# A two-layer graph attention network on one core: where the first layer's messages are kept, and when TensorE makes them

## Chip, cores, metric
One core of a Trainium2 chip. The metric is the device time of one launch, in microseconds (us), lower is better; differences of about 0.2% can be told from no change.

## What is computed
A graph of 6250 nodes with 128 features and 206,250 edges, sorted by destination. Two attention layers, each on the normalised nodes, each added to its input. The first layer has 4 heads of 32 channels and 64 attributes per edge:

```python
h = maximum(layernorm(x), 0)
xl, xr, ee = h @ Wl + bl, h @ Wr + br, edge_attr @ We        # per head: 4 x 32
msg = xl[src] + xr[dst] + ee
score = einsum('ehc,hc->eh', leaky_relu(msg, 0.2), att)
alpha = softmax of score over the edges of one destination
out = segment_sum(alpha * xl[src], dst) + bias_out           # then graph norm, relu, x + ...
```

The second layer (8 heads of 16) has no edge attributes and its score is a sum of one number of the source and one of the destination. Every node also has an edge to itself, which the stages between and behind the edge loops add.

The kernel splits the leaky relu: leaky(m) = 0.2 m + 0.8 max(m, 0). The linear part of a score is a linear function of the message's parts, so each head carries a 33rd column with it. The score is then the sum of 32 values 0.8 att max(m, 0) and that column.

## The kernel before
`program` runs in order: `prepare` (normalise, tables of xl and xr, 0 to about 102 us), `edges` for the first layer, `middle`, `edges` for the second layer, `merge`. The change is in `edges`, in the parts under `if edge` (first layer only); its code for the second layer stays.

**Tiling.** Edges are taken in 538 groups of 384 (three tiles of 128), nodes in 49 windows of 128. A step pairs a group with a window; there are 590 steps in 118 batches of five (`NG`); a group that spans two windows has two steps. `b`, `c` and `cc` are a batch, the one before it and the one before that: `b` makes scores, `c` runs a segmented maximum over them, `cc` is summed.

**GpSimd** gathers: per group three indirect DMAs of 128 rows of 132 floats each into `rows`, a ring of 16 groups in SBUF (L670). The offsets come from `src_k` in SBUF. `land` (L676) signals a group, after the next one's gathers are issued. A slot is free when `weigh_rows` (L1080) has used it.

**SP** loads a step's attributes twice, turned (`attrT`, 5 buffers, after `msg_made` of the step five before) and plain (`val`).

**ScalarE**, per step: the one-hot matrix of destinations in two operations (L740 three times, L747), the copy of its transposed form from PSUM (`keep_turned`, L758), and `relu` (L763).

**TensorE**, per step and in this order: `messages` (L840 and L842: attributes by We, and transposed one-hot by xr, 12 passes into one PSUM bank of a ring of three), `turn_hot` (L817), `sums` (L882, one-hot by weighted values), and in turns q = 0 to 3 of a batch the small products of the maximum: `turn_scores` (L852) at the start of q = 1, `turn_ends`, `turn_inits`, `turn_tops` at the ends of q = 1, 2, 3.

**VectorE**, per step (turn n): `add_rows` of step n+1 (L953: messages in PSUM + gathered rows -> `mes` in SBUF), `add_sums` of step n-10 (L1092, PSUM + SBUF), `weigh` of n (L960, SBUF by SBUF, 396 wide with the linear column), `reduce` of n (L966), one or two `weigh_rows` (L1080: rows in SBUF by probabilities in PSUM), and between them the scans and small operations of the maximum (L994 to L1059). `add_rows` waits in L951 to L953 for `msg_made`, for the landed rows and for `scored` of three steps before.

`relu` lies between `add_rows` and `weigh`; VectorE runs `add_rows` one step ahead so that ScalarE has time for it. All orders are written out by hand; the engines meet by semaphores alone: `msg_made` (TensorE), `msg_added`, `weighted`, `scored` (VectorE), `relu_made` (ScalarE). The names in the profile carry `gatv_` in the first layer and `gat_` in the second.

Of the kernel before, what the change touches and what calls it, by code (L numbers as in the profile page):

```python
# [28 lines left out]
P = 128  # L29
# [45 lines left out]
def bc(ap, *shape):  # L75

    return ap.to_broadcast(list(shape))
# [474 lines left out]
def edges(nc, kit, io, t, lay):  # L552
# [11 lines left out]
    with ExitStack() as ctx:  # L564
# [18 lines left out]
        hotT = [sb(f"hotT{i}", [P, GS * P], F32 if edge else BF16) for i in range(RING)]  # L583
        if edge:
            attrT = [sb(f"attrT{i}", [P, GE]) for i in range(NG)]
            mes = [sb(f"mes{i}", [P, GS * H, R]) for i in range(RING)]
        else:

            parts = sb("parts", [P, WINDOWS, 3, H], BF16)
            rest = sb("rest", [P, 2, WINDOWS, H])  # L590
            split = sem("split")
# [28 lines left out]
        if edge:  # L620
            attrs_in = [sem(f"attrs_in{i}") for i in range(NG)]
            vals_in = [sem(f"vals_in{i}") for i in range(RING)]
            relu_made, weighted, padded = sem("relu_made"), sem("weighted"), sem("padded")
        else:
            joined = sem("joined")
        turned, scanned, ends_made = sem("turned"), sem("scanned"), sem("ends_made")
# [90 lines left out]
        def _(act):  # L717
# [39 lines left out]
                    act.activation(hot0[b.slot][:, :], hotT_ps[:, 0:1], ACT.Copy)  # L757
                act.activation(hotT[step_slot(b, q)][:, :], hotT_ps[:, 0:GS * P], ACT.Copy).then_inc(hotT_made, 1)  # L758

            def relu(b, q):  # L760
                act.wait_ge(msg_added, b.no * NG + q + 1)
                part = mes[step_slot(b, q)][:, :, 0:C]
                act.activation(part, part, ACT.Relu).then_inc(relu_made, 1)  # L763

            def probabilities(c):
                act.wait_ge(dif_made, c.no + 1)
                if c.some_before:
# [13 lines left out]
            def batch(b):  # L781
                c = behind(b, 1)
                if b.after(2).exists():
                    stage(b.after(2))
                if c:
                    chain_resets(c)
                for q in range(NG):
                    later(b, q, 4, off_nodes)
                    later(b, q, 3, keep_turned)
                    later(b, q, 4, one_hot)  # L790
                    if edge:
                        later(b, q, 1, relu)
                    if q == 3 and c:
                        probabilities(c)
                        factor(c)
# [4 lines left out]
            for q in range(4):  # L800
                off_nodes(FIRST, q)
                one_hot(FIRST, q)
                if q < 3:
                    keep_turned(FIRST, q)
            if edge:
                relu(FIRST, 0)
            run(act, batch, 1)

        @block.tensor
        def _(pe):  # L810
# [9 lines left out]
            def messages(b, q):  # L820
# [4 lines left out]
                if edge:  # L825
                    pe.wait_ge(attrs_in[q], (b.no + 1) * 16)
                    if b.some_before or q >= RING:
                        pe.wait_ge(msg_added, g + 1 - RING)
                elif q == 0 and b.reuses:
                    pe.wait_ge(msg_added, b.no - RING + 1)  # L830
                if edge:
# [58 lines left out]
            def batch(b):  # L890
                c, cc = behind(b, 1), behind(b, 2)
                for q in range(NG):
                    if c and q == 1:
                        turn_scores(c)
                    later(b, q, 2, messages)
                    later(b, q, 3, turn_hot)
                    if cc:
                        sums(cc, q)
                    if c and q in (1, 2, 3):
                        (turn_ends, turn_inits, turn_tops)[q - 1](c)  # L900

            if edge:
                pe.wait_ge(prepared, PREPARED)
# [10 lines left out]
        def _(dve):  # L914
            dve.memset(t.acc[:, :], 0.0).then_inc(prepared, 1)
            if edge:
                for u in range(NG):
                    dve.memset(attrT[u][DE:P, :], 0.0).then_inc(padded, 1)
                dve.wait_ge(padded, NG)
                for u in range(NG):  # L920
                    dve.memset(attrT[u][DE:DE + 1, :], 1.0).then_inc(prepared, 1)  # L921
            dve.wait_ge(prepared, PREPARED)
            if not edge:
                table = lay.dst_table[:, :].rearrange("p (w h) -> p w h", h=H)
# [20 lines left out]
            def add_rows(b, q):  # L945

                g = b.no * NG + q
                need = needed(g)
                dve.wait_ge(msg_made, g + 1)
                dve.wait_ge(landed, need)  # L950
                if b.some_before or q >= RING:  # L951
                    dve.wait_ge(scored, g + 1 - RING)
                dve.tensor_tensor(mes[step_slot(b, q)][:, :, :].rearrange("p a r -> p (a r)"), msg[step_slot(b, q)][:, 0:GS * RW],  # L953
                                  rows_of(need), ALU.add).then_inc(msg_added, 1)

            def weigh(b, q):

                dve.wait_ge(relu_made, b.no * NG + q + 1)
                part = mes[step_slot(b, q)][:, :, :].rearrange("p (g h) r -> p g (h r)", g=GS)
                dve.tensor_tensor(part, part, bc(t.att08[:, :, :].rearrange("p h r -> p (h r)").unsqueeze(1), P, GS, RW), ALU.mult).then_inc(weighted, 1)  # L960

            def reduce(b, q):
                dve.wait_ge(weighted, b.no * NG + q + 1)
                if b.reuses and q == 0:
                    dve.wait_ge(dif_made, b.no - RING + 1)
                dve.tensor_reduce(score[b.slot][:, :, q * GS:(q + 1) * GS].rearrange("p h g -> p g h"),  # L966
                                  mes[step_slot(b, q)][:, :, :].rearrange("p (g h) r -> p g h r", h=H), AX, ALU.add).then_inc(scored, 1)

            def scores_gat(b):

# [958 lines left out]
```

## Time and profile before

| | us |
|---|---|
| median of three runs (lowest, highest) | 4499.5 (4490.5, 4499.9) |
| the profiled execution | 4501.1 |
| its span in the profile | 4499.4 |
| busy: TensorE | 3338.0 |
| VectorE | 3216.5 |
| GpSimd | 3178.7 |
| ScalarE | 2912.4 |

The profile is of one execution. "Busy" leaves out waits, register operations and the issuing of DMAs; the idle time of a group of instructions is what the engine spent idle just before them, with the engine that ended it. "issue" stands for idle time that the profile puts down to no other engine. First-layer loop: about 102 to 2213 us; second-layer loop: about 2360 to 4390.

### The profile page before, as it was taken

The numbers are of one execution on the slowest core, as the hardware profiler recorded it, in microseconds if no ns is written. First come the engines' busy times: TensorE is split into PE (matmuls) and PEld (weight loads), VectorE is DVE, ScalarE is ACT, GpSimd is POOL, SyncE is SP. The second block draws the span as 40 slices with busy tenths as digits, with TensorE's granted clock in tenths as the row PEclk, the third lists the DMA queues.
The fourth block names the chain that finished last, engine by engine and source line by source line (L and its number), as shares of the span: only waits on it lengthen the run. The fifth ranks groups of instructions, "written<-read, shape, count | busy, mean of one in ns | idle before, by whom it ended". The sixth has DMA issues, their size and how long they took to land. (4 is left out here: it accounts for less than half of the span.)

```text
span 4499.4 us, 104400 instructions
## 1 busy us (share of the span) xinstructions
PE 3338.0 (74%) x22476; PEld 2893.3 (64%) x22477; DVE 3216.5 (71%) x9860; ACT 2912.4 (65%) x8454; POOL 3178.7 (71%) x3294
## 2 busy tenths in 40 slices
PE   5889998998999998999835666666666666666662
PEld 3788887888888887888734555555555555555541
DVE  4788888888888888888765656555556555565557
ACT  3877777777777777777356656666656666666660
POOL 1777777777777777777417777777777777777771
PEclk8999999999999999999866878777778777777775
DMA  4444444444444444444332222222222222222223
GB/s 100 113 109 111 112 111 108 113 110 110 111 110 112 110 109 112 111 110 113 74 85 60 60 59 60 60 59 59 60 59 60 59 60 59 60 60 60 59 59 90
DMA packets 456705, 384.06 MB, mean 85 GB/s; under 512 B 308419, under 2 KB 401318, under 8 KB 456458
## 3 DMA queue, kind: packets, MB, share of 16 engines
q0 software_dynamic: 106256, 232.59, 23.0%
q1 hardware_dynamic: 349482, 146.10, 13.2%
q10 hardware_dynamic: 720, 3.21, 0.2%
q14 instruction: 230, 1.88, 0.1%
q8 instruction: 17, 0.28, 0.0%
HBM read 367.45 MB, written 14.15 MB: 85 GB/s over the span
## 5 line engine op out<-in xcount | busy, mean ns | idle before, releaser
L670 POOL DMA_INDIRECT gatv_rows<-table,src_k x1614 | 1579.5, 979 | 492.9 <-issue 458.8
L670 POOL DMA_INDIRECT gat_rows<-table,src_k x1614 | 1531.9, 949 | 492.9 <-issue 466.1
L840 PE MATMUL gatv_msg<-we,gatv_attrT 128*128 128x132 f32 x3540 | 744.6, 292 | 108.4 <-ACT gatv_hotT L758 70.2
L882 PE MATMUL gatv_agg<-gatv_val,gatv_hot 128*128 128x201 f32 x3540 | 709.2, 336 | 7.4 <-DVE acc L1092 6.3
L882 PE MATMUL gat_agg<-gat_val,gat_hot 128*128 128x144 f32 x3540 | 692.7, 345 | 1.6 <-DVE acc L1092 1.6
L842 PE MATMUL gatv_msg<-xr,gatv_hotT 128*128 x3540 | 691.6, 277 | 0.0
L840 PEld LDWEIGHTS gatv_msg<-we,gatv_attrT 128*128 128x128 f32 x3540 | 536.7, 190 | 193.5 <-ACT gatv_hotT L758 88.2
L758 ACT ACTIVATE gat_hotT<-gat_hotT_ps 128x384 bf16<-128x384 f32 x590 | 283.6, 481 | 561.8 <-PE gat_hotT_ps L817 559.5
L882 PEld LDWEIGHTS gat_agg<-gat_val,gat_hot 128*128 128x128 f32 x3540 | 624.7, 245 | 5.5 <-issue 2.3
L740 ACT ACTIVATE gat_hot<-iota,gat_place 128x128 f32<-128x128 f32 x1770 | 577.5, 390 | 70.0 <-PE gat_agg L882 59.0
L763 ACT ACTIVATE gatv_mes<-gatv_mes 128x384 f32<-128x384 f32 x590 | 308.2, 522 | 474.9 <-DVE gatv_mes L953 451.5
L882 PEld LDWEIGHTS gatv_agg<-gatv_val,gatv_hot 128*128 128x128 f32 x3540 | 585.8, 192 | 15.0 <-issue 13.8
L740 ACT ACTIVATE gatv_hot<-iota,gatv_place 128x128 f32<-128x128 f32 x1770 | 574.6, 387 | 17.3 <-DVE gatv_attrT L921 14.4
L842 PEld LDWEIGHTS gatv_msg<-xr,gatv_hotT 128*128 128x128 f32 x3540 | 539.2, 191 | 0.0
L953 DVE TENSOR_TENSOR gatv_mes<-gatv_msg,gatv_rows 128x396 f32<-128x396 f32 x590 | 333.6, 565 | 265.8 <-issue 191.0
L817 PE MATMUL gat_hotT_ps<-ident,gat_hot 128*128 128x128 f32 x1770 | 401.9, 349 | 50.0 <-DVE gat_parts L926 23.5
L982 DVE TENSOR_TENSOR gat_raw<-gat_raw,gat_rows 128x24 f32<-128x24 f32 x590 | 118.1, 200 | 434.5 <-POOLq L676 251.1
L852 PE MATMUL gat_mx<-ident,gat_score 128*120 128x128 f32 x118 | 49.1, 416 | 500.1 <-DVE gat_score L987 500.1
L1092 DVE TENSOR_TENSOR acc<-gat_agg,acc 128x144 f32 x590 | 181.4, 308 | 291.7 <-PE gat_agg L882 274.1
L747 ACT ACTIVATE gat_hot<-gat_hot,ones 128x384 f32<-128x384 f32 x590 | 357.7, 606 | 0.1
L747 ACT ACTIVATE gatv_hot<-gatv_hot,ones 128x384 f32<-128x384 f32 x590 | 356.9, 605 | 0.1
L852 PEld LDWEIGHTS gat_mx<-ident,gat_score 128*120 128x120 f32 x118 | 20.0, 169 | 523.6 <-issue 523.6
(269 smaller groups left out, 6025.2 us busy)
## 6 DMA issues: line engine op xcount, KB each, us to landing
gatv_attrT<-in_attrT SPq DMA_DIRECT2D x590, 96.0 KB
gatv_val<-in_attr SPq DMA_DIRECT2D x590, 96.0 KB
gatv_rows<-table,src_k POOLq DMA_INDIRECT x1614
gat_rows<-table,src_k POOLq DMA_INDIRECT x1614
gat_res<-resets_r SPq DMA_DIRECT2D x118, 60.5 KB
gatv_res<-resets_r SPq DMA_DIRECT2D x118, 30.2 KB
gatm_own<-table POOLq DMA_DIRECT2D x7, 476.0 KB, 4.3
m_own<-table SPq DMA_DIRECT2D x7, 462.0 KB, 7.2
```

The lines of the kernel that those rows point to most:

```text
L670: pool.indirect_dma_start(rows[:, at:at + RW], None, lay.table, bass.IndirectOffsetOnAxis(t.src_k[:, group * GS + j:group * GS + j + 1], 0 ...
L740: ins = act.activation(hot[b.slot][:, s, :], t.iota[:, :], ACT.Abs, bias=place[b.slot][:, s:s + 1])
L747: act.activation(part, part, ACT.Relu, scale=-1.0, bias=t.ones[:, 0:1]).then_inc(hot_made, 1)
L758: act.activation(hotT[step_slot(b, q)][:, :], hotT_ps[:, 0:GS * P], ACT.Copy).then_inc(hotT_made, 1)
L763: act.activation(part, part, ACT.Relu).then_inc(relu_made, 1)
L817: ins = pe.transpose(hotT_ps[:, j * P:(j + 1) * P], hot[b.slot][:, q * GS + j, :], t.ident[:, :])
L840: pe.matmul(out, attrT[q][:, j * P:(j + 1) * P], t.we[:, :, :].rearrange("k h r -> k (h r)"), start=True, stop=False)
L842: ins = pe.matmul(out, turned_hot[:, j * P:(j + 1) * P], dst, start=False, stop=True)
L882: ins = pe.matmul(agg[q % 2][:, 0:VW], hot[c.slot][:, s, :], val[c.slot][:, s, :], start=j == 0, stop=j == GS - 1)
L953: dve.tensor_tensor(mes[step_slot(b, q)][:, :, :].rearrange("p a r -> p (a r)"), msg[step_slot(b, q)][:, 0:GS * RW], rows_of(need), ALU.ad ...
L982: dve.tensor_tensor(part, part, rows_of(need).rearrange("p (g h r) -> p g h r", h=H, r=R)[:, :, :, C], ALU.add).then_inc(joined, 1)
L1092: dve.tensor_tensor(a, agg[q % 2][:, 0:VW], a, ALU.add).then_inc(added, 1)
```

## The change
In the first layer `add_rows` writes its sum back into the PSUM bank of the messages; the SBUF tiles `mes` go. `relu` on ScalarE goes, and `weigh` does both: one `scalar_tensor_tensor` on VectorE, max with 0 and then times the weights, on the 32 channels of each head, in place in PSUM. The weights are spread once to 384 columns (`wide_att`) in SBUF. `reduce` reads PSUM. As the bank is now in use until the scores are made, `messages` waits for `scored` and no longer for `msg_added`. And in TensorE's turn `messages` stands last, behind `sums`, the small products and `turn_hot`.

```diff
@@ tiles and semaphores
-            mes = [sb(f"mes{i}", [P, GS * H, R]) for i in range(RING)]
+            wide_att = sb("wide_att", [P, GS * H, C])
...
-            relu_made, weighted, padded = sem("relu_made"), sem("weighted"), sem("padded")
+            spread_att, weighted, padded = sem("spread_att"), sem("weighted"), sem("padded")
@@ ScalarE
-            def relu(b, q):
-                act.wait_ge(msg_added, b.no * NG + q + 1)
-                part = mes[step_slot(b, q)][:, :, 0:C]
-                act.activation(part, part, ACT.Relu).then_inc(relu_made, 1)
...
-                    if edge:
-                        later(b, q, 1, relu)
...
-            if edge:
-                relu(FIRST, 0)
@@ TensorE
                     if b.some_before or q >= RING:
-                        pe.wait_ge(msg_added, g + 1 - RING)
+                        pe.wait_ge(scored, g + 1 - RING)
...
-                    later(b, q, 2, messages)
-                    later(b, q, 3, turn_hot)
+                    if not edge:
+                        later(b, q, 2, messages)
+                        later(b, q, 3, turn_hot)
                     if cc:
                         sums(cc, q)
                     if c and q in (1, 2, 3):
                         (turn_ends, turn_inits, turn_tops)[q - 1](c)
+                    if edge:
+                        later(b, q, 3, turn_hot)
+                        later(b, q, 2, messages)
@@ VectorE
+                dve.tensor_copy(wide_att[:, :, :].rearrange("p (g h) c -> p g h c", h=H),
+                                bc(t.att08[:, :, 0:C].unsqueeze(1), P, GS, H, C)).then_inc(spread_att, 1)
+                dve.wait_ge(spread_att, 1)
...
-                if b.some_before or q >= RING:
-                    dve.wait_ge(scored, g + 1 - RING)
-                dve.tensor_tensor(mes[step_slot(b, q)][:, :, :].rearrange("p a r -> p (a r)"), msg[step_slot(b, q)][:, 0:GS * RW],
-                                  rows_of(need), ALU.add).then_inc(msg_added, 1)
+                part = msg[step_slot(b, q)][:, 0:GS * RW]
+                dve.tensor_tensor(part, part, rows_of(need), ALU.add).then_inc(msg_added, 1)
...
-                dve.wait_ge(relu_made, b.no * NG + q + 1)
-                part = mes[step_slot(b, q)][:, :, :].rearrange("p (g h) r -> p g (h r)", g=GS)
-                dve.tensor_tensor(part, part, bc(t.att08[:, :, :].rearrange("p h r -> p (h r)").unsqueeze(1), P, GS, RW), ALU.mult).then_inc(weighted, 1)
+                dve.wait_ge(msg_added, b.no * NG + q + 1)
+                part = messages_of(b, q)[:, :, 0:C]
+                dve.scalar_tensor_tensor(part, part, 0.0, wide_att[:, :, :], ALU.max, ALU.mult).then_inc(weighted, 1)
...
-                                  mes[step_slot(b, q)][:, :, :].rearrange("p (g h) r -> p g h r", h=H), AX, ALU.add).then_inc(scored, 1)
+                                  messages_of(b, q).rearrange("p (g h) r -> p g h r", h=H), AX, ALU.add).then_inc(scored, 1)
```

## Rows read from the trace of the kernel before

**Rows 1.** Three stretches: length, busy PE, PEld, DVE, ACT, POOL (instructions), PEclk, DMA, GB/s.
```profile
102.00:2175.00 2073.00, 1864.82 (x13418) 1665.87 (x13418) 1767.47 (x5116) 1512.26 (x4344) 1579.97 (x1620) 0.99 0.47 111
2175.00:2213.00 38.00, 29.28 (x152) 25.23 (x152) 28.98 (x89) 8.51 (x26) 0.00 (x0) 0.87 0.06 6
2364.00:4389.00 2025.00, 1280.06 (x8157) 1072.05 (x8158) 1190.43 (x4186) 1279.09 (x3768) 1531.29 (x1614) 0.77 0.27 60
```

**Rows 2.** Costliest groups of the page: busy us, mean ns | idle us before <-releaser.
```profile
L670 POOL DMA_INDIRECT gatv_rows<-table,src_k x1614 | 1579.5, 979 | 492.9 <-issue 458.8
L670 POOL DMA_INDIRECT gat_rows<-table,src_k x1614 | 1531.9, 949 | 492.9 <-issue 466.1
```

**Rows 3.** Timeline, 1019 to 1026 us: start us, us, engine line op [idle <-releaser].
```profile
1019.03 0.37 DVE L1092 TENSOR_TENSOR acc<-gatv_agg,acc 128x201 f32 x1
1019.11 0.94 POOL L670 DMA_INDIRECT gatv_rows<-table,src_k  x1 [0.30 <-issue]
...
1020.14 0.53 DVE L960 TENSOR_TENSOR gatv_mes<-gatv_mes,att 128x396 f32<-128x396 f32 x1
1020.36 1.14 POOL L670 DMA_INDIRECT gatv_rows<-table,src_k  x1 [0.30 <-issue]
...
1024.19 0.54 DVE L960 TENSOR_TENSOR gatv_mes<-gatv_mes,att 128x396 f32<-128x396 f32 x1
1024.30 1.25 POOL L670 DMA_INDIRECT gatv_rows<-table,src_k  x1 [0.30 <-issue]
1024.65 0.27 DVE L1049 TENSOR_TENSOR gatv_top<-gatv_fwd,gatv_bwd 60x128 f32<-60x128 f32 x1
```

**Rows 4.** Source view of line L670: duration ns min/median/max; idle until.
```profile
L670 POOL DMA_INDIRECT gatv_rows<-table,src_k x1614: 939/945/1645, 102.7 to 2173.9; - x180
L670 POOL DMA_INDIRECT gat_rows<-table,src_k x1614: 940/944/1337, 2363.4 to 4387.1; - x180
...
  DVE gatv_val L1080: 5.5, 18
```

**Rows 5.** Groups by line and form in 102 to 2175 us, columns as rows 2.
```profile
L953 DVE TENSOR_TENSOR gatv_mes<-gatv_msg,gatv_rows 128x396 f32<-128x396 f32 x585 | 330.8, 565 | 262.8 <-issue 188.0 <-POOLq L676 51.4 <-PE gatv_msg L842 15.8
L960 DVE TENSOR_TENSOR gatv_mes<-gatv_mes,att 128x396 f32<-128x396 f32 x584 | 323.0, 553 | 3.2 <-ACT gatv_mes L763 3.2
L966 DVE TENSOR_REDUCE gatv_score<-gatv_mes 128x12 f32<-128x396 f32 x584 | 321.7, 551 | 4.2
L1080 DVE TENSOR_TENSOR gatv_val<-gatv_rows,gatv_prob 128x384 f32<-128x384 f32 x575 | 310.7, 540 | 0.8 <-ACT gatv_prob L769 0.8
L763 ACT ACTIVATE gatv_mes<-gatv_mes 128x384 f32<-128x384 f32 x585 | 305.6, 522 | 465.6 <-DVE gatv_mes L953 442.2 <-issue 19.3
```

**Rows 6.** Source view of line L952, VectorE's sequencer: wait ns min/median/max.
```profile
L952 DVEq EVENT_SEMAPHORE  x587: 49/564/3339, 131.6 to 2192.1; - x196
```

**Rows 7.** VectorE's groups by form elsewhere in the kernel, columns as rows 2.
```profile
L974 DVE TENSOR_REDUCE gat_raw<-gat_msg 128x120 f32<-128x360 f32 x118 | 61.9, 524 | 13.3 <-PE gat_msg L844 13.0 <-issue 0.3
...
L359 DVE SCALAR_TENSOR_TENSOR stage<-out,std,bias 128x132 f32<-128x132 f32 x49 | 16.8, 354 | 25.2 <-PE out L476 23.2
...
L368 DVE SCALAR_TENSOR_TENSOR keyx<-inside,node 128x384 f32<-128x384 f32 x5 | 2.8, 559 | 0.2
...
L1459 DVE TENSOR_TENSOR m_mes<-m_bank,m_mes 128x132 f32<-128x132 f32 x7 | 2.0, 284 | 0.0
```

**Rows 8.** Timeline, 1013 to 1017 us, TensorE and VectorE at a batch's end.
```profile
1013.11 0.55 DVE L966 TENSOR_REDUCE gatv_score<-gatv_mes 128x12 f32<-128x396 f32 x1
...
1014.52 0.49 PE L840 MATMUL gatv_msg<-we,gatv_attrT 128*128 128x132 f32 x2 [0.44 <-ACT gatv_hotT L758]
...
1015.90 0.40 DVE L994 TENSOR_TENSOR_SCAN gatv_fwd<-gatv_res,gatv_mx 60x128 f32<-60x128 f32 x1
1015.97 0.49 PE L817 MATMUL gatv_hotT_ps<-ident,gatv_hot 128*128 128x128 f32 x3
...
1016.30 1.19 PE L882 MATMUL gatv_agg<-gatv_val,gatv_hot 128*128 128x201 f32 x6
```

More of the change, by code:

```diff
@@ L950, in add_rows, with messages_of @@
                 dve.wait_ge(landed, need)
-                if b.some_before or q >= RING:
-                    dve.wait_ge(scored, g + 1 - RING)
-                dve.tensor_tensor(mes[step_slot(b, q)][:, :, :].rearrange("p a r -> p (a r)"), msg[step_slot(b, q)][:, 0:GS * RW],
-                                  rows_of(need), ALU.add).then_inc(msg_added, 1)
+                part = msg[step_slot(b, q)][:, 0:GS * RW]
+                dve.tensor_tensor(part, part, rows_of(need), ALU.add).then_inc(msg_added, 1)
+            def messages_of(b, q):
+                return msg[step_slot(b, q)][:, 0:GS * RW].rearrange("p (a r) -> p a r", r=R)
             def weigh(b, q):
-                dve.wait_ge(relu_made, b.no * NG + q + 1)
-                part = mes[step_slot(b, q)][:, :, :].rearrange("p (g h) r -> p g (h r)", g=GS)
-                dve.tensor_tensor(part, part, bc(t.att08[:, :, :].rearrange("p h r -> p (h r)").unsqueeze(1), P, GS, RW), ALU.mult).then_inc(weighted, 1)
+                dve.wait_ge(msg_added, b.no * NG + q + 1)
+                part = messages_of(b, q)[:, :, 0:C]
+                dve.scalar_tensor_tensor(part, part, 0.0, wide_att[:, :, :], ALU.max, ALU.mult).then_inc(weighted, 1)
             def reduce(b, q):
```

## Prediction
> **What bounds the kernel now.** I read the busy time by stage first [rows 1]. The first layer's edge loop (102 to 2175 us) is 2073 us long, and no engine is full: TensorE (PE) is busy for 1864.8 us, VectorE (DVE) 1767.5, GpSimd (POOL) 1580.0, ScalarE (ACT) 1512.3. So busy shares don't name the bound, and I looked at which engine is never kept waiting by another. That is GpSimd. It issues 1614 gathers of table rows, three for each group of 384 edges, with 1579.5 us in them and 492.9 us between them [rows 2], together 2072.4 us: the whole stage. The 492.9 us is 0.305 us per gather, and the gathers of the second layer have the same 492.9 us; single gaps are 0.30 us [rows 3], so this is the cost of issuing, not waiting. VectorE is named as the releaser of a gather 18 times for 5.5 us [rows 4], again 0.3 us each. Nothing holds GpSimd up; it runs at its own pace.
>
> The other side of the same coin is VectorE. Its largest idle time is 262.8 us before `add_rows` (L953), for 585 of them [rows 5]; the page calls most of it "issue", but 51.4 us are put down to POOLq L676, the signal that a group's rows have landed, and VectorE's sequencer sits in the wait of L952 for 564 ns at the median, 587 times [rows 6]. VectorE waits at the head of a step for the gathered rows. Without that wait its step would be (2073 - 262.8)/590 = 3.07 us, while the stage gives it 3.51. Slack: 262.8/590 = 0.445 us per step. TensorE has (2073 - 1864.8)/118 = 1.76 us of slack per batch of five steps.
>
> What sets GpSimd's pace is then the length of a gather, and this differs between the layers: 979 ns on average in the first, 949 in the second [rows 2], though the median is nearly the same, 945 and 944 [rows 4]. A minority is long, up to 1.645 us. The timeline shows which [rows 3]. The gather at 1019.11 runs beside `add_sums` (L1092, one input in PSUM) and takes 0.94. The gather at 1020.36 begins while `weigh` (L960) runs, and takes 1.14. The gather at 1024.30 begins inside another L960, which is followed at once by L1049, and takes 1.25. L960 and L1049 read both their inputs from SBUF. Four operations of a step are about as long, L953, L966, L1080 and L960, but L960 alone has two SBUF inputs, and it is absent from the second layer. My reading: a gather that meets L960 stands until VectorE is through.
>
> The Trainium skill, page SBUF — State Buffer, section "Who interferes with whom", says that an operation with two SBUF inputs contends with a GpSimd instruction that reads SBUF, one with at most one SBUF input does not; the trace agrees [rows 3]. The same section infers that tensor_tensor cannot stall the making of descriptors. By that the extra 30 ns would not be L960's, and removing it would give 0; this is rival 3 below.
>
> **The change, part by part.**
> 1. `weigh` becomes max with 0 and a product, in place in PSUM, with the spread weights from SBUF: one SBUF input instead of two. By my reading the long gathers go. Two bounds: if the first layer's gathers become like the second layer's, 1579.5 - 1531.9 = 47.6 us are gained [rows 2]; if every gather takes its median, (979 - 945) x 1614 = 54.9 us [rows 2, 4]. The nearer row is the second layer's, where L1023, L1029, L1049, L1071 remain as they will here; but there L1023 and L1029 are adjacent, here `weigh` will part them. I take 50.
> 2. VectorE's own time. `weigh`: 553 ns before. An operation on 384 elements with one PSUM and one SBUF input takes 540 (L1080) [rows 5]; the fused form takes 559 on 384 elements from SBUF (L368), and with a PSUM input it took 354 on 132 where a plain sum of that size took 284, 70 ns more [rows 7]. So 540 to 540 + 70 = 610; I take 560. `reduce` now reads PSUM: the second layer's, 360 elements in 524 (L974) [rows 7], scaled by 36 elements at 1.04 ns (the slope from 132 elements, L1459, 284 [rows 7], to 396, L953, 565 [rows 5], is 1.06) gives about 562, against 551. `add_rows` reads the same and writes PSUM; no row has VectorE writing PSUM. Bounds: no dearer than now (565), or, should a read and a write of one bank share its rate, twice the 396 elements' streaming, +0.43 us. I take no change, as nearly all PSUM rows stream at 1.04 to 1.06 ns an element. A gain is excluded: none of rows 5 and 7 streams faster than about 1.04 ns an element. Sum: +0.02 us per step, inside the slack of 0.445, cost nothing. This cover shrinks by 50/590 = 0.085 to 0.36.
> 3. ACT loses `relu`: 305.6 us and its wait of 465.6 [rows 5]. ScalarE isn't on the path; worth 0. The hand-over from L953 through L763 to L960 goes too; L960 waited for it 3.2 us in all, worth 0 to 3. The SBUF copy `mes` and its wait on `scored` go: 0.
> 4. The spread weights: one copy of 384 elements ahead of the loop, about 0.5 us (L1080's size), while GpSimd is already gathering: 0.
> 5. TensorE. `messages` (M) of step n+2 now comes last in turn n, behind the sums (S), the small scan products and the turning of the one-hots (H). It waits for `scored` of step n-1, the end of VectorE's turn n-1, instead of `msg_added`. Queued behind it are the next turn's S and, after the last step of a batch, the transposition of scores (L852), for which VectorE's scan (L994) waits. M takes 1014.52 to 1015.97 = 1.45 us, H 0.33, S 1.19 [rows 8]. M of n+2 may start at the end of reduce n-1 and is needed at the add_rows of turn n+1, a whole turn (3.4 us) plus a weigh_rows (0.54) later: 2.5 us to spare. The tight place is the batch's end. Now the scan starts 2.24 us after the reduce (1013.66 to 1015.90 [rows 8]), because VectorE has other work first. After the change TensorE does M (1.45), L852 (about H's 0.33) and two hand-overs of about 0.2 to 0.4 each in that time: 2.1 to 2.5 us. At worst VectorE stands 0.3 us per batch, against 5 x 0.36 = 1.8 us of its slack: 0. Behind L852, S (1.19) now stands before the turning of the ends, with two scans (0.40 each) to be finished; a stall there is at most some tenths of the 1.34 us per batch that TensorE keeps. M no longer follows its one-hots within a turn, so its waits for L758 mostly go; TensorE isn't the bound: 0.
> 6. SP's loads of attributes follow `msg_made` and are five steps ahead, 17 us; M moves about 2 us later: 0. GpSimd's queue isn't moved past anything.
> 7. The tail (2175 to 2213 us, no gathers) has VectorE 29.0 us busy of 38 [rows 1], with the same length of operations: -2 to +2, take 0. The second layer has no edit.
>
> Sum: 50 us off the profiled execution. It took 4501.1 us (span 4499.4); so 4451. The median of the runs, 4499.5, is 1.6 lower: forecast 4450 us. What is late next is still GpSimd: 1614 x (0.948 + 0.305) = 2022 us.
>
> **The rivals.**
> Rival 1, slower: VectorE becomes the bound through PSUM writes. The place is `add_rows` and `weigh`, both now reading and writing one bank. From +0.36 us per step on they decide; from +0.445 on the kernel is slower. If both stream at half rate, the extra is 396 x 1.04 + 384 x 1.04 = 0.81 us: 590 x (3.07 + 0.81) = 2289 us for the stage, +216, 4716 us. One of them at half rate: 590 x 3.48 = 2053, -20, 4480 us. For it: no row shows such a write. Against: reads from PSUM cost nothing extra in any row. Chance 0.05 for both, 0.05 for one.
> Rival 2, slower: TensorE's order. If M's wait on `scored` serialises TensorE and VectorE, each batch pays; up to 1.34 us it is hidden, and over 1.76 us it is slower. With M, S and both hand-overs in series once per batch, 3.0 us: +1.3 x 118 = 150 us, 4650. Against: the 2.5 us to spare in part 5. Chance 0.03.
> Rival 3, no change: the long gathers have another cause than L960's second input (or the new form holds gathers as well): about 4500 us. For it: the rule inferred above, and that L1049 is involved in the worst. Against: the second layer, which has L1049 too, and 949 ns. Chance 0.07.
> Rival 4: gain over 58 us, because gathers also speed up otherwise: 0.03.
>
> **How the numbers follow.** The forecast's case, 43 to 57 us gained, has 0.77: 4443 to 4457 us, widened by the 9 us over which the three runs spread, 4438 to 4462. The range goes on to rival 1's milder half: 4438 to 4482. Within 0.2% (about 9 us, what a measurement of this kernel can tell from no change) is rival 3, 0.07; slower are rival 1 in full and rival 2, 0.08; the rest, 0.85, is faster. What the range leaves out: rival 1 in full, rivals 2, 3 and 4, together 0.18.
>
> **What would show it.** Right: gathers of the first layer at 945 to 949 ns on average, few over 1 us; the stage about 2023 us; L953 still preceded by VectorE's largest idle time, about 0.36 us per step; the new `weigh` near 560 ns, `reduce` near 560; no `relu`. Rival 1: L953 or `weigh` near 1 us, and gathers released by L1080. Rival 2: long waits of L840 on L966, or of L994 on L852. Rival 3: gathers still at 979. The forecast is wrong above all if something other than GpSimd becomes the last to be ready within the next 50 us of the stage.

## The result

The changed kernel takes 4451.6 us (median of four runs, 4450.8 to 4458.5) against 4496.5 for the kernel before: a ratio of 0.9907, 95% interval 0.9895 to 0.9920. The forecast was 4450. The profiled executions are 4458.5 and 4501.1 us, 42.7 apart; the profiled one is the longest of the four of after, the other three lie between 4450.8 and 4451.7.

Busy time by stage, as in [rows 1]: the loop, the tail, the second layer's loop; columns as there.

```profile
102.00:2130.00 2028.00, 1865.19 (x13397) 1670.11 (x13398) 1761.36 (x5116) 1248.02 (x3757) 1531.98 (x1620) 0.99 0.48 113
2130.00:2170.00 40.00, 29.43 (x175) 25.67 (x174) 32.08 (x95) 6.89 (x24) 0.45 (x2) 0.96 0.12 24
2320.00:4345.00 2025.00, 1281.48 (x8160) 1071.90 (x8161) 1189.06 (x4186) 1278.99 (x3768) 1532.13 (x1612) 0.77 0.27 59
```

The first loop is shorter by what GpSimd is busy for less: 1580.0 - 1532.0 = 48 us. TensorE and VectorE do the same work in less time, ScalarE is rid of 264 us, and the experiment that gives them back (e4, e9) shows that this is worth nothing that can be told. The page's two rows for the gathers, which answer to [rows 2] (busy us, mean ns, idle us before), come first; those of the source view of line L670 (duration ns min/median/max), which answer to [rows 4], second:

```profile
L670 POOL DMA_INDIRECT gat_rows<-table,src_k x1614 | 1534.3, 951 | 491.9 <-issue 462.4
L670 POOL DMA_INDIRECT gatv_rows<-table,src_k x1614 | 1531.5, 949 | 493.4 <-issue 469.0
```
```profile
L670 POOL DMA_INDIRECT gatv_rows<-table,src_k x1614: 941/947/1123, 105.5 to 2129.2; - x180
L670 POOL DMA_INDIRECT gat_rows<-table,src_k x1614: 941/947/1336, 2317.2 to 4342.3; - x180
```

The first layer's gathers went from 979 to 949 ns on average and the longest from 1645 to 1123 ns. The second layer's stayed (949 and 951 ns). From the first gather's start to the last one's end are 2024.7 us, before 2072.1. That is -47.4; the rest of the 42.7 is made of small differences in stages that the edit doesn't touch: the first gather starts 2.7 us later in this execution, the way from the first loop to the second is 1.6 shorter, the second loop 1.4 and the end 2.2 longer.

VectorE's groups in the first loop (102 to 2130 us), to be read beside [rows 5]:

```profile
L950 DVE TENSOR_TENSOR gatv_msg<-gatv_msg,gatv_rows 128x396 f32<-128x396 f32 x585 | 335.4, 573 | 211.5 <-POOLq L676 161.7 <-issue 26.2 <-PE gatv_msg L833 19.0
L965 DVE TENSOR_REDUCE gatv_score<-gatv_msg 128x12 f32<-128x396 f32 x583 | 324.6, 557 | 4.2
L959 DVE SCALAR_TENSOR_TENSOR gatv_msg<-gatv_msg,gatv_wide_att 128x384 f32<-128x384 f32 x584 | 318.6, 546 | 0.1
```

All three operations on PSUM cost what they cost on SBUF: `add_rows` 573 ns (565 before), `weigh` 546 (553), `reduce` 557 (551). VectorE still waits for landed rows at the head of each step, 211.5/590 = 0.36 us, and now the profile names the signal, POOLq L676, for most of it. GpSimd is the bound as before; it only runs faster.

In the timeline `weigh` (L959) lies beside gathers, and they keep their 0.94 to 0.95 us:

```profile
1015.69 0.95 POOL L670 DMA_INDIRECT gatv_rows<-table,src_k  x1 [0.30 <-issue]
1015.77 0.56 DVE L959 SCALAR_TENSOR_TENSOR gatv_msg<-gatv_msg,gatv_wide_att 128x384 f32<-128x384 f32 x1
...
1019.38 0.53 DVE L959 SCALAR_TENSOR_TENSOR gatv_msg<-gatv_msg,gatv_wide_att 128x384 f32<-128x384 f32 x1
1019.44 0.95 POOL L670 DMA_INDIRECT gatv_rows<-table,src_k  x1 [0.30 <-issue]
```

In [rows 3] a gather that began 0.11 us after L960 took 1.25; here one that begins 0.06 us after L959 takes 0.95. (The one at 1015.69 was already running when L959 began.)

A count over all 1614 gathers of the first layer in the two traces says the same without a choice of examples. Each gather is put down to the VectorE operation that was running when it began (to the earlier one where two overlap). "Long" is over 0.96 us, "extra" what the long ones take beyond the median.

| gather begins inside | before: gathers, long, extra us | after: gathers, long, extra us |
|---|---|---|
| `weigh` (L960; L959) | 153, 115, 17.7 | 170, 14, 1.3 |
| the chain's scan, directly ahead of `weigh` in its step (L1023; L1022) | 30, 29, 13.1 | 44, 20, 2.4 |
| the second forward scan, two operations ahead of `weigh` (L994; L993) | 68, 59, 19.2 | 31, 0, 0 |
| anything else or nothing | 1363, 25, 5.4 | 1369, 16, 1.1 |
| all | 1614, 228, 55.4 | 1614, 50, 4.8 |

Before, 115 of the 153 gathers that begin inside `weigh` are long, and 111 of the 115 end 0.81 to 0.83 us behind its end: so do the two of [rows 3], at 1021.50 and 1025.55, with L960's ends at 1020.67 and 1024.73. L1049 had no part in the second. Of 146 that begin inside `add_rows` (L953, PSUM and SBUF into SBUF) and 206 inside `reduce` (L966, one SBUF input) none is long. The 59 of the third line end 0.09 to 0.10 us behind the end of the L960 that follows, which starts 0.3 to 0.7 us after them. After the change, with the same scan, none of the gathers that begin in it is long, so these too go with L960; how it reaches a gather that had already begun stays open.

### The profile page after: what moved, and what is told of

It is laid out like the page before. It is cut to its first block and busy times, and to the rows that moved or that the text cites. A ratio compares the mean times of both kernels' runs of the same rounds, so it can differ in the third digit from the quotient of the medians.

```text
span 4456.8 us, 103736 instructions
## 1 busy us (share of the span) xinstructions
PE 3347.1 (75%) x22476; PEld 2904.4 (65%) x22477; DVE 3212.1 (72%) x9861; ACT 2645.2 (59%) x7864; POOL 3133.2 (70%) x3294
## 3 DMA queue, kind: packets, MB, share of 16 engines
q1 hardware_dynamic: 349482, 146.10, 13.1%
## 5 line engine op out<-in xcount | busy, mean ns | idle before, releaser
L670 POOL DMA_INDIRECT gat_rows<-table,src_k x1614 | 1534.3, 951 | 491.9 <-issue 462.4
L670 POOL DMA_INDIRECT gatv_rows<-table,src_k x1614 | 1531.5, 949 | 493.4 <-issue 469.0
L831 PE MATMUL gatv_msg<-we,gatv_attrT 128*128 128x132 f32 x3540 | 721.2, 286 | 19.8 <-issue 6.5
L758 ACT ACTIVATE gatv_hotT<-gatv_hotT_ps 128x384 f32<-128x384 f32 x590 | 288.9, 490 | 433.2 <-PE gatv_hotT_ps L808 413.5
L950 DVE TENSOR_TENSOR gatv_msg<-gatv_msg,gatv_rows 128x396 f32<-128x396 f32 x590 | 338.2, 573 | 214.0 <-POOLq L676 164.2
L843 PE MATMUL gat_mx<-ident,gat_score 128*120 128x128 f32 x118 | 49.6, 420 | 500.5 <-DVE gat_score L986 500.5
L843 PEld LDWEIGHTS gat_mx<-ident,gat_score 128*120 128x120 f32 x118 | 20.0, 170 | 524.3 <-issue 524.3
```

The costliest lines, as they stand in the source:

```text
L670: pool.indirect_dma_start(rows[:, at:at + RW], None, lay.table, bass.IndirectOffsetOnAxis(t.src_k[:, group * GS + j:group * GS + j + 1], 0 ...
L831: pe.matmul(out, attrT[q][:, j * P:(j + 1) * P], t.we[:, :, :].rearrange("k h r -> k (h r)"), start=True, stop=False)
L843: pe.transpose(mx[0:HG, 0:P], score[c.slot][:, :, :].rearrange("p h g -> p (h g)"), t.ident[:, :]).then_inc(turned, 1)
L950: dve.tensor_tensor(part, part, rows_of(need), ALU.add).then_inc(msg_added, 1)
```

## The experiments

The change has three parts that can be had one by one: TensorE's order, relu's removal from ScalarE, and the messages in PSUM. The theory is that the third alone brings the gain, through the gathers. Four kernels take the change apart, three put the suspected cause where the change never was, two measure VectorE's slack, and one tries to shorten the second layer's long gathers.

### The new order alone (e1_order_only)

```diff
--- the kernel before
-                    later(b, q, 2, messages)
-                    later(b, q, 3, turn_hot)
+                    if not edge:
+                        later(b, q, 2, messages)
+                        later(b, q, 3, turn_hot)
                     if cc:
                         sums(cc, q)
...
+                    if edge:
+                        later(b, q, 3, turn_hot)
+                        later(b, q, 2, messages)
```

> The kernel before with TensorE's new order alone: in the first layer the messages come last in the turn and the sums first; they still wait for msg_added, and relu, the SBUF messages and the two-SBUF-input product stay. Theory (GpSimd's gathers set the pace, and the product with two SBUF inputs lengthens them): gathers of the first layer stay at 979 ns, time 4497 +- 8 us. Rival (the new order brought the gain): 4452 us.

Measured: 4508.1 us, ratio 1.0031 (1.0019 to 1.0044). The page's row:

```profile
L670 POOL DMA_INDIRECT gatv_rows<-table,src_k x1614 | 1589.1, 985 | 491.8 <-issue 454.6
```

The order brings nothing by itself; it costs 13 us, a little beyond what the theory allowed. 9.6 us are in the gathers of the profiled executions (1589.1 against 1579.5), which are 7.9 us apart as a whole. GpSimd is still the bound. That the steps of VectorE now fall otherwise against the gathers, so that L960 meets more of them, fits the count: 242 gathers are long, with 65.9 us beyond the median, against 228 and 55.4 before. Of these 10.5 us more, 7.6 are in gathers that begin inside the chain's scan directly ahead of `weigh` (40 long and 20.7 us, against 29 and 13.1), and 3.2 in those that begin inside `weigh`.

### The change without the order (e2_old_order)

```diff
--- the changed kernel
-                    if not edge:
-                        later(b, q, 2, messages)
-                        later(b, q, 3, turn_hot)
+                    later(b, q, 2, messages)
+                    later(b, q, 3, turn_hot)
...
-                    if edge:
-                        later(b, q, 3, turn_hot)
-                        later(b, q, 2, messages)
```

> The changed kernel with the old order in TensorE's turn: messages first, then turned one-hots, then sums; they wait for scored. Theory: messages can't start before VectorE's reduce of the turn before, and the sums that VectorE adds second in its turn stand 3.0 us behind that (M 1.45 + H 0.33 + S 1.19), while VectorE reaches add_sums after weigh_rows and add_rows, 0.54 + 0.57 = 1.1 us. It stands about 1.9 us per step: a step of 3.07 + 1.9 = 5.0 us, stage 2930 us, time about 5350 us, with VectorE's idle time before add_sums and gathers released by weigh_rows. If the order is worth nothing: 4452.

Measured: 6451.0 us, ratio 1.435. The place is the expected one, the size is not. VectorE's groups in 1000 to 2000 us, 146 steps, and then the timeline of one of them:

```profile
L1087 DVE TENSOR_TENSOR acc<-gatv_agg,acc 128x201 f32 x146 | 53.8, 368 | 550.9 <-PE gatv_agg L873 550.9
```
```profile
1499.95 0.65 PE L831 MATMUL gatv_msg<-we,gatv_attrT 128*128 128x132 f32 x2
...
1501.71 0.85 PE L808 MATMUL gatv_hotT_ps<-ident,gatv_hot 128*128 128x128 f32 x3
1502.35 2.22 PE L873 MATMUL gatv_agg<-gatv_val,gatv_hot 128*128 128x201 f32 x6
...
1504.72 0.37 DVE L1087 TENSOR_TENSOR acc<-gatv_agg,acc 128x201 f32 x1 [5.24 <-PE gatv_agg L873]
...
1506.51 0.49 PE L831 MATMUL gatv_msg<-we,gatv_attrT 128*128 128x132 f32 x2 [1.64 <-DVE gatv_score L961]
```

A step takes 1000/146 = 6.85 us. VectorE stands 3.8 us per step before `add_sums` for TensorE's sums, and TensorE stands for VectorE's reduce: each waits for the other in turn.

GpSimd now waits too: over the first layer it is idle for 2437.7 us before its gathers, 2016.9 of them until `weigh_rows` (L1075).

I had expected 1.9 us per step before `add_sums`, with TensorE at its full speed. But in the first layer the page gives TensorE a granted clock of 0.7 in nearly all slices, where it had been 0.9; in 1000 to 2000 us it is 0.77. That is a mean over its two levels, 1.2 and 2.4 GHz, and the timeline has both: in 1499.50 to 1504.60 the granted clock is 0.50, and the sums take 2.22 us; in 1506.50 to 1509.50, after TensorE had stood for 1.64 us, it is 1.00, and they take 1.19. Over the 146 steps the sums take 1.61 us on average, between 1.19 and 2.22 (1.20 before). From the start of the messages to the end of the sums it is 4.4 us on average, where I had 3.0: 1.4 of the 1.85 us that the step is longer than forecast. So messages in PSUM need the messages last: the bank is held until `reduce`, and whoever fills it first in a turn makes the sums wait.

### Everything but the place (e3_mes_in_sbuf)

The new order, no relu on ScalarE, the fused operation; only the sums of `add_rows` go to SBUF.

```diff
--- the changed kernel
+            mes = [sb(f"mes{i}", [P, GS * H, R]) for i in range(RING)]
...
-                part = msg[step_slot(b, q)][:, 0:GS * RW]
-                dve.tensor_tensor(part, part, rows_of(need), ALU.add).then_inc(msg_added, 1)
+                if b.some_before or q >= RING:
+                    dve.wait_ge(scored, g + 1 - RING)
+                dve.tensor_tensor(mes[step_slot(b, q)][:, :, :].rearrange("p a r -> p (a r)"), msg[step_slot(b, q)][:, 0:GS * RW],
+                                  rows_of(need), ALU.add).then_inc(msg_added, 1)
...
-                return msg[step_slot(b, q)][:, 0:GS * RW].rearrange("p (a r) -> p a r", r=R)
+                return mes[step_slot(b, q)][:, :, :]
```

> The changed kernel (new order, no relu on ScalarE, fused clip and product), but add_rows writes its sums to SBUF tiles, so that the fused operation has two SBUF inputs again and reduce reads SBUF. Theory: the gathers lengthen again to about 975 to 980 ns, 42 to 50 us longer than the changed kernel: 4494 to 4502 us. Rivals (the gain is from the dropped relu, or from the order): 4452 us with gathers at 949.

Measured: 4499.2 us, ratio 1.0012 (1.0003 to 1.0022).

```profile
L671 POOL DMA_INDIRECT gatv_rows<-table,src_k x1614 | 1578.7, 978 | 492.0 <-issue 452.7
```

The whole gain is gone, and the gathers are back at 978 ns. What the change dropped and reordered is still dropped and reordered here. The count is that of before: 242 long gathers, 55.4 us beyond the median. Four things returned together: the product's second SBUF input, the writes of `add_rows` and of the product to SBUF, the read of `reduce` from SBUF, and the wait on `scored`. This run doesn't tell them apart. The gathers of before do, by where they begin: inside the product they are long, inside `add_rows`, which writes SBUF, and inside `reduce`, which reads it, none is; and e5a makes long gathers with an added product alone.

### Everything but the fused operation (e4_relu_kept, e9_relu_again)

ScalarE does relu again, in PSUM, between `add_rows` and a plain product.

```diff
--- the changed kernel
+            def relu(b, q):
+                act.wait_ge(msg_added, b.no * NG + q + 1)
+                part = msg[step_slot(b, q)][:, 0:GS * RW].rearrange("p (a r) -> p a r", r=R)[:, :, 0:C]
+                act.activation(part, part, ACT.Relu).then_inc(relu_made, 1)
...
-                dve.wait_ge(msg_added, b.no * NG + q + 1)
+                dve.wait_ge(relu_made, b.no * NG + q + 1)
                 part = messages_of(b, q)[:, :, 0:C]
-                dve.scalar_tensor_tensor(part, part, 0.0, wide_att[:, :, :], ALU.max, ALU.mult).then_inc(weighted, 1)
+                dve.tensor_tensor(part, part, wide_att[:, :, :], ALU.mult).then_inc(weighted, 1)
```

> The changed kernel with relu still on ScalarE, now in place in PSUM, and the product as tensor_tensor in PSUM with the spread weights from SBUF (one SBUF input). Theory: relu is off the path: gathers at 949 ns, 4452 +- 6 us. Rival (dropping relu brought the gain): 4490 or more.

Measured: 4445.7 us, ratio 0.9892 (0.9876 to 0.9909), with gathers at 946 ns. As it was 6 us below the changed kernel, both ran once more in one series.

> The changed kernel once more, beside the three others of this series. In the series before, kernels that hold its first layer unchanged took 4446 to 4448 us. Expected 4446 to 4452 us, ratio to before about 0.990.

> The kernel with relu kept on ScalarE, in PSUM, once more beside the changed kernel. Theory (ScalarE's relu and the fused form are both off the path): the same time as the changed kernel within 3 us. Rival (the fused form costs some us in gathers): 5 us below it.

Measured: the changed kernel 4450.1 us, ratio 0.9899 (0.9881 to 0.9917); with relu on ScalarE 4446.5, ratio 0.9895 (0.9878 to 0.9912). The 3.6 us between them are a little more than my 3 and less than the rival's 5, and the intervals lie on one another, so neither is shown. Against the rival speak the gathers: 1526.9 us in the first layer with relu kept, and 1526.7 to 1529.8 in the kernels of these series that have the fused form in an otherwise unchanged first layer. Dropping ScalarE's relu (306 us before, 283 here) is worth nothing that can be told. The kernel that keeps it is no slower.

### The cause put elsewhere (e5a_two_sbuf, e5b_one_sbuf, e5c_copy)

The second layer has no `weigh`. In each of its steps VectorE gets one more operation on unused tiles of 396 elements.

```diff
--- the changed kernel, VectorE's turn, last in each step of the second layer
+                    if not edge and b.exists():
+                        dve.wait_ge(extra_done, b.no * NG + q + 1)
+                        dve.tensor_tensor(extra_out[:, :], extra_in[:, :], extra_in[:, :], ALU.mult).then_inc(extra_done, 1)
--- e5b: in its place
+                        dve.tensor_reduce(extra_out[:, 0:12], extra_in[:, :].rearrange("p (a r) -> p a r", r=33), AX, ALU.add).then_inc(extra_done, 1)
--- e5c: in its place
+                        dve.tensor_copy(extra_out[:, :], extra_in[:, :]).then_inc(extra_done, 1)
```

> The changed kernel with one more operation per step of the second layer, whose code the change doesn't touch: tensor_tensor of 396 elements, both inputs in SBUF, result to an unused tile, 590 times, about 0.55 us each. VectorE idles 835 us of the second layer's 2025, so it has 1.4 us of slack per step. Theory (a gather stands while VectorE reads two SBUF inputs): the second layer's gathers grow from 951 to about 975 to 985 ns, time +40 to +55 us: 4492 to 4507. Rival (the long gathers had another cause, as VectorE's load): gathers 951, 4452.

> As the kernel with the extra two-input operation in the second layer, but the extra operation is a tensor_reduce of 396 SBUF elements, one input, as long as it (0.55 us). Theory: gathers stay at 951 ns, 4452 +- 8 us. Rival (any SBUF operation of VectorE of this length lengthens gathers): the same +40 to +55 us.

> As before, but the extra operation is a tensor_copy of 396 elements, SBUF to SBUF, one input, which I expect to take about 0.35 us. Theory in its narrow form (two SBUF inputs): gathers 951 ns, 4452. The Trainium skill, page SBUF - State Buffer, section Who interferes with whom, says that a copy in a two-port mode holds GpSimd off too; by that the gathers lengthen, by 0.35/0.55 of the two-input case: +25 to +35 us, about 4480.

Measured: 4482.2 us (ratio 0.9972, 0.9962 to 0.9982), 4447.7 (0.9897, 0.9880 to 0.9913), 4453.5 (0.9906, 0.9887 to 0.9926). The rows of the second layer's gathers on the pages of the three, and those of the extra operation from the groups of the first two:

```profile
L672 POOL DMA_INDIRECT gat_rows<-table,src_k x1614 | 1566.6, 971 | 491.9 <-issue 469.7
```
```profile
L672 POOL DMA_INDIRECT gat_rows<-table,src_k x1614 | 1532.3, 949 | 492.3 <-issue 457.6
```
```profile
L672 POOL DMA_INDIRECT gat_rows<-table,src_k x1614 | 1537.7, 953 | 492.0 <-issue 459.7
```
```profile
L1149 DVE TENSOR_TENSOR gat_extra_out<-gat_extra_in 128x396 f32<-128x396 f32 x590 | 333.0, 564 | 0.1
```
```profile
L1149 DVE TENSOR_REDUCE gat_extra_out<-gat_extra_in 128x12 f32<-128x396 f32 x590 | 327.7, 555 | 0.1
```

Two operations of the same length on the same SBUF tile, in the same place, on an engine with time to spare: the one with two inputs (both the same tile) adds 1566.6 - 1532.3 = 34.3 us to the gathers and 34.5 us to the kernel, the one with one input adds nothing. They also differ in what they write, 396 elements against 12; but the copy writes 396 as well and adds 5.4 us, and of the 260 gathers of before that begin inside `weigh_rows` (L1080, 384 elements to SBUF) only 5 are long. The size is 34.3/590 = 58 ns per operation, below my 40 to 55 us; beside L960 in the first layer it was 48 us, 81 ns per operation. There two in five of the L960 stood next to another operation with two SBUF inputs (L1023 or L1049), and by the table above 32 of the 55 us were in gathers that had begun in a scan ahead of it. The timeline of the first of the three shows a gather that began inside the sum, and one that was already running when it began:

```profile
3006.12 0.56 DVE L1149 TENSOR_TENSOR gat_extra_out<-gat_extra_in 128x396 f32<-128x396 f32 x1
3006.23 1.27 POOL L672 DMA_INDIRECT gat_rows<-table,src_k  x1 [0.30 <-DVE gat_val L1084]
```
```profile
3003.74 0.94 POOL L672 DMA_INDIRECT gat_rows<-table,src_k  x1 [0.30 <-issue]
3004.08 0.56 DVE L1149 TENSOR_TENSOR gat_extra_out<-gat_extra_in 128x396 f32<-128x396 f32 x1
```

The gathers of the three second layers can be counted by where they begin. With the sum, 282 begin inside it, 209 of them are long (over 0.96 us), and all 209 end 0.81 to 0.83 us behind its end. 436 were already running when it began; 16 of these are long, no larger a share than beside the reduce (30 of 472). With the reduce, 260 begin inside it and none is long. So a gather that begins during the sum takes longer by what the sum still has to run, less about 0.12 us.

The copy has one input and does the same. It took 374 ns for 396 elements, where the reduce of as many took 555:

```profile
3110.10 0.36 DVE L1149 COPY gat_extra_out<-gat_extra_in 128x396 f32<-128x396 f32 x1
3110.17 1.11 POOL L672 DMA_INDIRECT gat_rows<-table,src_k  x1 [0.30 <-issue]
```

92 gathers begin inside it, 57 of them are long, and these end 0.81 to 0.82 us behind its end. Of those already running when it began, 32 more end 0.12 us behind it. The Trainium skill, page SBUF — State Buffer, section "Who interferes with whom", says that a copy in a two-port mode contends with GpSimd; the trace agrees, in these 57 and 32 gathers. What was wrong is the size that I took from it, 25 to 35 us, in proportion to the length of the operation; it added 5.4. A gather loses only what the operation has left when it begins, less 0.12 us, at most 0.24 us here against 0.44 with the sum, and in this kernel only 92 began inside the copy against 282 inside the sum. So the loss falls faster than the length. That the copy is harmless would be the wrong lesson.

### VectorE's slack (e6a_plus_short, e6b_plus_long)

```diff
--- the changed kernel, VectorE's turn, last in each step of the first layer
+                    if edge and b.exists():
+                        dve.tensor_reduce(extra_out[:, 0:3], extra_in[:, 0:99].rearrange("p (a r) -> p a r", r=33), AX, ALU.add).then_inc(extra_done, 1)
--- e6b: in its place
+                        dve.tensor_reduce(extra_out[:, 0:12], extra_in[:, 0:396].rearrange("p (a r) -> p a r", r=33), AX, ALU.add).then_inc(extra_done, 1)
```

> The changed kernel with one more tensor_reduce of 99 SBUF elements per step at the end of VectorE's turn in the first layer, about 0.25 us each, 590 times. VectorE's wait for landed rows is 0.36 us per step. Theory (GpSimd is the bound and VectorE has 0.36 us of slack): 4452 to 4465 us, VectorE's idle time before add_rows falls by about 0.2 us per step. Rival (VectorE is the bound now): +0.2 x 590 = +118 us, 4570.

> The changed kernel with one more tensor_reduce of 396 SBUF elements per step at the end of VectorE's turn in the first layer, 0.555 us each. VectorE's wait for rows is 0.36 us per step, so 0.1 to 0.2 us per step is beyond it. Theory: VectorE becomes the bound, (0.555 - 0.07 overlap - 0.36) x 590 = +70 us to (0.555 - 0.36) x 590 = +115: 4520 to 4565 us, the idle time before add_rows near 0 and GpSimd released by weigh_rows. If the slack were larger than measured: 4450.

Measured: 4445.8 us (ratio 0.9892, 0.9875 to 0.9908) and 4449.4 (0.9900, 0.9877 to 0.9923). The short one as expected. The long one should have made VectorE the bound, and did not. Its stage (102 to 2125 us), and `add_rows` with the extra operation over the whole layer:

```profile
102.00:2125.00 2023.00, 1852.73 (x13381) 1657.99 (x13381) 1976.16 (x5693) 1247.80 (x3753) 1527.46 (x1619) 0.99 0.47 113
```
```profile
L955 DVE TENSOR_TENSOR gatv_msg<-gatv_msg,gatv_rows 128x396 f32<-128x396 f32 x590 | 332.3, 563 | 27.5 <-PE gatv_msg L835 12.1 <-POOLq L678 9.9 <-issue 4.3
L1148 DVE TENSOR_REDUCE gatv_extra_out<-gatv_extra_in 128x12 f32<-128x396 f32 x590 | 325.0, 551 | 0.0
```

The same stretch of the changed kernel in its second series has 1760.7 us of VectorE busy. So the 582 added operations of this stretch, with durations of 551 ns, added 1976.2 - 1760.7 = 215 us, 0.37 us each. An operation in a full queue starts before the one ahead has ended (in [rows 3], L960 starts at 1024.19 and lasts 0.54, and L1049 starts at 1024.65), and the rows of both count the overlap. The added one lies 0.08 us inside the operation ahead and 0.07 us inside the `add_rows` behind, at the median, where there had been a wait; I had taken off 0.07 once. VectorE is now busy for 97.7% of the stage, and its idle time before `add_rows` over the whole layer fell from 214.0 (the profiled execution of after) to 27.5 us. The 0.36 us of idle time per step was right; comparing it with a duration was wrong. What is left after this operation is next to nothing.

### Parting the second layer's scans (e8_parted)

```diff
--- the changed kernel
+                if not edge and c and q == 1:
+                    chain_tiles(c)
                 if cc:
                     add_sums(cc, q)
-                if c and q == 1:
+                if edge and c and q == 1:
                     chain_tiles(c)
```

> The changed kernel, where in the second layer VectorE's turn q = 1 does chain_tiles before add_sums, so that an operation with a PSUM input parts the scan of two SBUF inputs (L1022) from the small SBUF operations behind it (L1028 to L1032). Theory: the second layer's long gathers beside them mostly go, 951 to about 946 ns, -6 us against the changed kernel: 4441 to 4445 us. Rival (these are not the cause, or the new wait costs as much): no difference.

Measured: 4447.7 us, ratio 0.9893 (0.9875 to 0.9910), the second layer's gathers 1532.6 us against 1533.2 for the changed kernel in that series. No difference. The count shows why: what makes gathers long in the second layer is the scan L1022 itself (0.68 us, two SBUF inputs), whatever stands behind it. Of 40 gathers that begin inside it 29 are long here, with 7.6 us beyond the median, and of 45 in the changed kernel of that series 22, with 5.9 us; in both they end about 0.76 us behind the scan's end. That is most of the 9.5 and 7.4 us by which the layer's gathers exceed the median in all, some 5 ns on average for each: the way from 945 to 950 ns.

### All together

GpSimd's sum over both layers' gathers and the time of the profiled execution of the same kernel: before 3111.4 and 4501.1 us; after 3065.8, 4458.5; order alone 3121.0, 4509.0; messages in SBUF 3108.1, 4498.0; relu kept 3058.4, 4443.9; two SBUF inputs in the second layer 3093.3, 4481.3; one input there 3059.7, 4445.9. For these and for all other runs with the new order or with the kernel before, the time less the gathers is 1385.5 to 1392.9 us. Only with the old order in the changed kernel, where GpSimd stood for VectorE, does this end.

## Why the prediction was right, point by point

- **GpSimd is the bound.** Right. The stage shortened with the gathers (-47.9 us of gathers, -47.4 from first to last), and one more operation on VectorE per step, short (e6a) or long (e6b), changed nothing.
- **The long gathers come from L960's two SBUF inputs.** Right. With everything else of the change present they return when the messages go back to SBUF (e3), and they can be made in the other layer by a sum of two SBUF inputs (e5a against e5b). Rival 3 falls with these. For these gathers, so does what the prediction drew from the inference of the Trainium skill, page SBUF — State Buffer, section "Who interferes with whom": that a sum cannot hold them up. Whether the making of descriptors stands or the reading of the offsets from SBUF, no run tells. The wording "a gather that meets L960 stands" was too wide: in the main it is a gather that begins while L960 runs. And the Trainium skill's rule for one SBUF input stands in the prediction without its condition, outside the two-port modes; e5c shows that the condition counts.
- **The size.** The gathers forecast 50 between bounds of 47.6 and 54.9; the profiled execution has 47.9, other executions with the same first layer in later series 50 to 53 (1529.8 to 1526.7 us of gathers against 1579.5). By the medians the gain is 44.9 us. That the time came within 1.6 us of the forecast is in part luck: the median of before fell from 4499.5 with three runs to 4496.5 with four.
- **PSUM costs VectorE nothing.** Right: 573, 546 and 557 ns against 565, 560 and 562 taken. The milder half of rival 1 did not come, nor the full one.
- **relu and ScalarE: 0.** Right (e4, e9).
- **TensorE's order: 0.** Right for the change, but my reasoning treated it as a harmless move. In fact it is the part without which the changed kernel takes 1.435 times as long as the one before (e2), and alone it costs 13 us (e1). The expected lock of the two engines is there if the messages come first. At a batch's end my estimate was that the scan would wait at most 0.3 us; before L993 of after the profile has 20.3 us of idle time released by L843, 0.2 us a batch, and 24.6 us of L848 waiting for the second scan, also 0.2. Both are covered as worked out.
- **The slack.** 0.36 us per step is what the changed kernel has (211.5/590). What went wrong is the use of it in the expectation of e6b, not in the prediction: an operation put into a wait costs less than its duration, 0.37 us for 0.551. Rival 1 is about operations that get longer, and how much longer they may get before VectorE decides no run tells.
- **Tail and head.** Tail 0: from the last gather to the second loop's first one it is 187.0 against 188.6 us. The head's 2.7 us of the profiled execution are not the change's doing: the other runs with this head (e5 to e8) start their first gather at 102.3 to 105.7 us.

## What to carry to other kernels

When no engine is full, look for the one whose gaps are all alike: here it was the bound at 76% busy, and what could be gained was in the durations of its own instructions. If most of these have one length and a minority is long, look at what was running when the long ones began; here an operation on VectorE with both inputs in SBUF held back the gathers that GpSimd issues, and moving one input to PSUM gave 1%. A buffer that is held longer moves the wait of whoever fills it: put that work last in its engine's turn.

## What the hardware showed that I had not expected

- A gather that begins while VectorE runs a `tensor_tensor` with two SBUF inputs, or an SBUF-to-SBUF copy of 396 elements, ends 0.81 to 0.83 us behind that operation's end (209 and 57 gathers; 0.94 us undisturbed). One that begins inside a `tensor_reduce` of the same tile is not touched (0 of 260).
- So the cost of an operation depends on its length and on how many gathers begin in it: on average over the second layer 58 ns for each sum of 0.56 us, 5.4 us/590 = 9 ns for each copy of 0.37 us, nothing for the reduce.
- VectorE reads and writes the same PSUM bank in place at the speed of SBUF: 573, 546 and 557 ns for 396, 384 and 396 elements.
- An operation of 551 ns, put where VectorE had waited, took 0.37 us of its busy time.
- With TensorE and VectorE waiting for each other once a step, the granted clock of TensorE was 0.77, where it had been 0.99 to 1.00, and the same sums took between 1.19 and 2.22 us, 1.61 on average, not 1.20.
